# One row of edges in 32 gathered by one-row transfers from SyncE and ScalarE, and half the blocks of the last mix on TensorE

## What was changed

In both convolutions row 31 of every 32 (48 rows, `LONE_ROUNDS`) is no longer gathered by GpSimd. SyncE and ScalarE each read the numbers of 64 of its 128 edges' sources into registers, eight at a time, and start one transfer of 1 KB for each, into one of eight places of its own. The slot numbers that TensorE reads are computed accordingly in the layout. In the last stage the blocks are taken in three parts of 18, 36 and 44; pairs with even numbers stay on VectorE, pairs with odd numbers go to TensorE, which multiplies by diagonal matrices of the gates that ScalarE makes, and ScalarE copies the sum from PSUM.

```diff
+QUADRANT = 32
+LONE = SLOTS * QT - 1
+LONE_SLOTS = 8
+LONE_ROUNDS = columns_of(E_GNN) // (SLOTS * QT)
+HALF_P = P // 2
+TOGETHER = 8
 def issue_gathers(nc, pool, table, idx, got, s_got, s_free):
...
-        for j in range(QT):
+        for j in range(QT if g % SLOTS < SLOTS - 1 else QT - 1):
             nc.gpsimd.indirect_dma_start(
...
+class LoneRows:
...
+    def load_list(self, r):
+        self.eng.dma_start(self.listed[0:1, self.p0:self.p0 + HALF_P],
+                           self.src_rows[bass.ds(r * (SLOTS * QT) + LONE, 1), self.p0:self.p0 + HALF_P]).then_inc(self.s_list, 16)
...
+    def fetch(self, n, h):
+        at = self.p0 + n * TOGETHER
+        nodes = self.nc.values_load_multi_w_load_instructions(
+            self.listed[0:1, at:at + TOGETHER], engines=[self.engine], min_val=0, max_val=NP - 1,
...
+        for p, node in enumerate(nodes):
+            self.eng.dma_start(self.got[at + p:at + p + 1, LONE + h, :], self.table[bass.ds(node, 1), :]).then_inc(
+                self.s_row[n * TOGETHER // (HALF_P // 2)], 16)
...
+def pass_on(nc, sp, freed, lone, s_got, s_rows, s_mm, s_free, s_act):
+    def step(r, h, s, has_lone):
...
+        sp.wait_ge(s_got[s], r * each + each)
+        if s == SLOTS - 1 and has_lone:
+            sp.sem_inc(lone.s_pass)
+            lone.await_rows(r)
+            sp.wait_ge(s_act, r + 1)
         sp.sem_inc(s_rows)
         if done is not None:
             sp.wait_ge(s_mm, done)
             sp.sem_inc(s_free)
+        if has_lone:
+            if s == 0:
+                lone.await_list(r)
+                lone.fetch(0, h)
+            if s < SLOTS - 1:
+                lone.fetch(s + 1, h)
+            if s == SLOTS - 2 and more(r, 1, LONE_ROUNDS):
+                lone.load_list(r + 1)
...
+def lone_round(act, lone, r, h, s_free, s_act):
+    lone.await_list(r)
+    if past(r, LONE_SLOTS):
+        act.wait_ge(s_free, r * SLOTS - (LONE_SLOTS - 1) * SLOTS)
+        act.sem_inc(lone.s_pass)
+    for n in range(HALF_P // TOGETHER):
+        lone.fetch(n, h)
+    if more(r, 1, LONE_ROUNDS):
+        lone.load_list(r + 1)
+    lone.await_rows(r)
+    act.sem_inc(s_act)
...
-    parts = ((0, GATE_SPLIT), (GATE_SPLIT, NW))
+PARTS = ((0, 18), (18, 54), (54, NW))
...
+            @block.tensor
+            def _(pe):
+                for i, k in enumerate(by_pe):
+                    s = k % HELD
+                    pe.wait_ge(s_in[s], 32 * (k // HELD + 1))
+                    if i >= BANKS:
+                        pe.wait_ge(s_drain, i - BANKS + 1)
+                    for t in range(XT):
+                        nc.tensor.matmul(mixed[:, i % BANKS, t, :], c["ident"][:, :], res[:, s, t, :], start=True, stop=False)
+                        if t == 0:
+                            pe.wait_ge(s_diag, i + 1)
+                        for e in range(NE):
+                            m = nc.tensor.matmul(mixed[:, i % BANKS, t, :], diag[:, i % 2, t, e, :], y[:, s, t, e, :],
+                                                 start=False, stop=(e == NE - 1))
+                    m.then_inc(s_mix, 1)
...
+                    for t in range(XT):
+                        for e in range(NE):
+                            m = nc.scalar.activation(diag[:, i % 2, t, e, :], c["ident"][:, :], ACT.Copy,
+                                                     scale=gates[:, k * XT + t, e:e + 1])
...
+                    nc.scalar.copy(res[:, k % HELD, :, :], mixed[:, i % BANKS, :, :]).then_inc(s_drain, 1)
...
-                    while (k + 1) * XT <= hi:
-                        mix(k)
-                        k += 1
+                    dve.sem_inc(s_gates)
+                    for k in by_dve:
+                        if part_of[k] == n:
+                            mix(k)
```

More of the change, by code:

```diff
@@ L777, in lay_out @@
         row_n = step_i[0:1, :]
+        turn_n = step_f[0:1, :].bitcast(I32)
         passed = sb("passed", [P, sets])
@@ L876, in _ @@
                     dve.wait_ge(s_rowd, q + 1)
-                    me.did(v.tensor_scalar(win_row[0:1, at], ps[0:1, 3, 0:chunk], float(NW - 1), None, ALU.min))
+                    me.did(v.tensor_scalar(win_row[:, at], ps[QUADRANT:QUADRANT + 1, 3, 0:chunk], float(NW - 1), None, ALU.min))
                     me.link(v.tensor_tensor(row_of[:, :], ps[0:1, 2, 0:chunk], step_f[0:1, at], ALU.add))
@@ L883, in _ @@
                                        ALU.bitwise_and))
+                me.did(v.tensor_scalar(turn_n, row_n[:, :], LONE.bit_length(), LONE_SLOTS - 1, ALU.arith_shift_right, ALU.bitwise_and))
+                me.settle()
+                me.link(v.scalar_tensor_tensor(turn_n.rearrange("a (k j) -> a k j", j=QT), fed[:, :, 1:1 + QT], float(LONE), turn_n.rearrange("a (k j) -> a k j", j=QT),
+                                               ALU.is_equal, ALU.mult))
+                me.did(v.tensor_tensor(fed[:, :, 1:1 + QT], fed[:, :, 1:1 + QT], turn_n.rearrange("a (k j) -> a k j", j=QT), ALU.add))
                 last_of = row_n[:, :].rearrange("a (k j) -> a k j", j=QT)[:, :, QT - 1]
@@ L953, in issue_gathers, with octets, __init__, await_list @@
                 in_offset=bass.IndirectOffsetOnAxis(ap=idx[:, g * QT + j:g * QT + j + 1], axis=0)).then_inc(s_got[g % SLOTS], 16)
-def pass_on(nc, sp, freed, s_got, s_rows, s_mm, s_free):
-    def step(g, i, s, first, last):
+def octets(eng, body):
+    assert LONE_ROUNDS % LONE_SLOTS == 0
+    for h in range(LONE_SLOTS):
+        body(h, h)
+    with eng.Fori(1, LONE_ROUNDS // LONE_SLOTS - 1) as o:
+        for h in range(LONE_SLOTS):
+            body(o * LONE_SLOTS + h, h)
+    for h in range(LONE_SLOTS):
+        body(LONE_ROUNDS - LONE_SLOTS + h, h)
+class LoneRows:
+    def __init__(self, nc, eng, engine, sem, name, listed, p0, src_rows, table, got):
+        self.nc, self.eng, self.engine, self.listed, self.p0 = nc, eng, engine, listed, p0
+        self.src_rows, self.table, self.got = src_rows, table, got
+        self.s_list, self.s_pass = sem(name + "_list"), sem(name + "_pass")
+        self.s_row = [sem(name + "_row0"), sem(name + "_row1")]
+    def load_list(self, r):
+        self.eng.dma_start(self.listed[0:1, self.p0:self.p0 + HALF_P],
+                           self.src_rows[bass.ds(r * (SLOTS * QT) + LONE, 1), self.p0:self.p0 + HALF_P]).then_inc(self.s_list, 16)
+    def await_list(self, r):
+        self.eng.wait_ge(self.s_list, r * 16 + 16)
+        self.eng.sem_inc(self.s_pass)
+    def fetch(self, n, h):
+        at = self.p0 + n * TOGETHER
+        nodes = self.nc.values_load_multi_w_load_instructions(
+            self.listed[0:1, at:at + TOGETHER], engines=[self.engine], min_val=0, max_val=NP - 1,
+            skip_runtime_bounds_check_because="a source is a node, and the list's filling is node 0")[1]
+        for p, node in enumerate(nodes):
+            self.eng.dma_start(self.got[at + p:at + p + 1, LONE + h, :], self.table[bass.ds(node, 1), :]).then_inc(
+                self.s_row[n * TOGETHER // (HALF_P // 2)], 16)
+    def await_rows(self, r):
+        for s_row in self.s_row:
+            self.eng.wait_ge(s_row, r * (8 * HALF_P) + 8 * HALF_P)
+def pass_on(nc, sp, freed, lone, s_got, s_rows, s_mm, s_free, s_act):
+    def step(r, h, s, has_lone):
+        g = r * SLOTS + s
         done = None
@@ L961, in step @@
             done = sp.value_load(freed[0:1, bass.ds(g - 2, 1)], min_val=1, max_val=tiles_bound(E_GNN) // QT)
-        sp.wait_ge(s_got[s], i * (16 * QT) + 16 * QT)
+        each = 16 * (QT if s < SLOTS - 1 else QT - 1)
+        sp.wait_ge(s_got[s], r * each + each)
[3 more added lines that the diff above has]
+            sp.wait_ge(s_act, r + 1)
         sp.sem_inc(s_rows)
@@ L966, in step, with one_round @@
             sp.sem_inc(s_free)
-    rounds(sp, sets_bound(E_GNN) // SLOTS, step)
+        if has_lone:
[6 more added lines that the diff above has]
+                lone.load_list(r + 1)
+    lone.load_list(0)
+    def one_round(r, h):
+        for s in range(SLOTS):
+            step(r, h, s, True)
+    octets(sp, one_round)
+    for s in range(SLOTS):
+        step(LONE_ROUNDS, 0, s, False)
+def lone_round(act, lone, r, h, s_free, s_act):
[9 more added lines that the diff above has]
+    act.sem_inc(s_act)
 def row_slots(nc, feed, k):
@@ L974, in row_slots @@
     slots = nc.values_load_multi_w_load_instructions(
-        feed[0:1, bass.ds(at + 1, QT)], engines=[mybir.EngineType.PE], min_val=0, max_val=SLOTS * QT - 1,
-        skip_runtime_bounds_check_because="the row's number is masked to a slot")[1]
+        feed[0:1, bass.ds(at + 1, QT)], engines=[mybir.EngineType.PE], min_val=0, max_val=LONE + LONE_SLOTS - 1,
+        skip_runtime_bounds_check_because="a slot is made of masked parts of the row's number")[1]
     return needed, slots
@@ L981, with convolve @@
 COUNTED = (SR + CT * SLOTS // 2 - 1) // (CT * SLOTS // 2) * (CT * SLOTS // 2)
-def convolve(nc, c, ps, tag, table, Z, idx, lo_f, win_row, feed, freed, count):
```

(113 more changed lines are left out.)

## What the kernel has to compute

```python
def gcn_conv(x, W, b, src, dst, num_nodes):      # 12,500 nodes, 200,000 edges (sorted by dst), D = 256
    ...
    norm = dinv[src] * dinv[dst]
    xw = x @ W
    msg = xw[src] * norm[:, None]                # a gather of one row per edge
    out = jax.ops.segment_sum(msg, dst, num_segments=num_nodes)
    return out + b
...
h = gcn_conv(emb_weight, W1, b1, src, dst, N)
h = gcn_conv(h, W2, b2, src, dst, N)
...
topk_s, topk_i = jax.lax.top_k(scores, TOP_K)    # 4 experts, the best 2
w = jax.nn.softmax(topk_s, axis=-1)
out = jnp.zeros_like(x)
for ei in range(NUM_EXPERTS):
    g = jnp.where(topk_i == ei, w, 0.0).sum(-1)
    hh = jax.nn.gelu(x @ W1[ei] + b1[ei], approximate=False)
    out = out + g[..., None] * (hh @ W2[ei] + b2[ei])
...
x = x + out
```

## Where the time went without the edit

| | before |
|---|---|
| median of three runs | 6437.08 us |
| profiled execution, its own time | 6419.6 us |
| its span in the trace | 6417.6 us |
| PE busy | 4114.6 us (64%) |
| DVE busy | 3390.1 us (53%) |
| ACT busy | 567.8 us (9%) |
| POOL busy | 4330.1 us (67%) |
| first convolution, 281 to 2275 us: PE, DVE, POOL busy | 1162, 1175, 1515 us of 1994 |
| second convolution, 2425 to 4387 us: PE, DVE, POOL busy | 1198, 1211, 1482 us of 1962 |
| last stage, 6120 to 6418 us: PE, DVE, POOL busy | 0, 216, 95 us of 298 |
| granted clock in these three | 0.79, 0.79, 0.50 |

### Profiler output for the unedited kernel

The page is one execution under the profiler, slowest core; times in us unless marked ns, Lnnn a source line. Parts: engine busy times, 40 slices in busy tenths (PEclk is TensorE's granted clock), DMA queues, the critical chain, the costliest instruction groups (busy, mean ns, idle before and its releaser), DMA issues. The chain is left out here.

```text
span 6417.6 us, 69082 instructions
## 1 busy us (share of the span) xinstructions
PE 4114.6 (64%) x15903; PEld 3190.1 (50%) x15904; DVE 3390.1 (53%) x6770; ACT 567.8 (9%) x1348; POOL 4330.1 (67%) x4488
## 2 busy tenths in 40 slices
PE   0355555555665585556565666667789999999700
PEld 0134444444444464444444444445778888888600
DVE  4666555566655565566566666666712222222249
ACT  2000000000000010000000000001522222222200
POOL 6577777777777716777777777772077777777660
PEclk9977778888777897787778877888599999999855
DMA  3333333333333333333333333333622222222266
GB/s 112 118 109 103 103 104 105 103 104 103 104 112 104 105 93 105 105 105 105 105 105 105 105 105 105 105 105 85 201 77 67 67 59 67 75 64 61 62 244 252
DMA packets 361483, 677.19 MB, mean 106 GB/s; under 512 B 93645, under 2 KB 230612, under 8 KB 359873
## 3 DMA queue, kind: packets, MB, share of 16 engines
q0 software_dynamic: 193216, 430.42, 24.0%
q1 hardware_dynamic: 152298, 214.48, 9.9%
q10 hardware_dynamic: 15798, 30.41, 1.2%
HBM read 543.84 MB, written 132.75 MB: 105 GB/s over the span
## 5 line engine op out<-in xcount | busy, mean ns | idle before, releaser
L951 POOL DMA_INDIRECT v_got<-rows,gnn_idx x1568 | 1482.4, 945 | 629.0 <-issue 477.3
L951 POOL DMA_INDIRECT u_got<-rows,gnn_idx x1568 | 1514.3, 966 | 477.5 <-issue 477.5
L1366 PE MATMUL ps<-u_got,u_hot 128*128 x3328 | 1147.3, 506 | 834.0 <-issue 326.9
L1084 PE MATMUL ps<-v_got,v_hot 128*128 x3328 | 1135.8, 502 | 728.4 <-SPq L963 398.1
L1366 PEld LDWEIGHTS ps<-u_got,u_hot 128*128 128x128 f32 x3328 | 800.1, 252 | 1175.8 <-issue 1036.7
L1877 POOL DMA_INDIRECT a_got<-rows,ffn_idx x1122 | 1080.4, 963 | 341.9 <-issue 341.9
L1084 PEld LDWEIGHTS ps<-v_got,v_hot 128*128 128x128 f32 x3328 | 791.7, 249 | 998.1 <-issue 861.7
L1176 DVE TENSOR_TENSOR Z<-Z,ps 128x256 f32 x1664 | 698.5, 420 | 813.9 <-PE ps L1366 630.8
L1054 DVE TENSOR_TENSOR Z<-Z,ps 128x256 f32 x1664 | 698.8, 420 | 742.9 <-PE ps L1084 559.2
L1980 PE MATMUL ps<-a_xt,a_w 128*128 128x256 f32 x3136 | 703.4, 380 | 8.4 <-DMA a_b2r<-in_L_ffn_b 8.4
L1991 PE MATMUL ps<-a_w,a_hid 128*128 128x256 f32 x3136 | 700.8, 379 | 0.0
(11 more groups left out here) (396 smaller groups left out, 2463.0 us busy)
## 6 DMA issues: line engine op xcount, KB each, us to landing
made<-a_y SPq DMA_DIRECT2D x49, 1024.0 KB, 4.6
g_y<-made SPq DMA_DIRECT2D x49, 1024.0 KB, 8.4
u_got<-rows,gnn_idx POOLq DMA_INDIRECT x1568, 2.7
v_got<-rows,gnn_idx POOLq DMA_INDIRECT x1568, 2.7
a_got<-rows,ffn_idx POOLq DMA_INDIRECT x1122
places<-a_rows ACTq DMA_DIRECT2D x11, 1224.0 KB, 5.7
rows<-Z SPq DMA_DIRECT2D x7, 1792.0 KB, 12.2
rows<-Z SPq DMA_DIRECT2D x49, 256.0 KB, 2.2
```

Source lines behind the costliest of these rows:

```text
L951: nc.gpsimd.indirect_dma_start(out=got[:, g % SLOTS * QT + j, :], out_offset=None, in_=table, in_offset=bass.IndirectOffsetOnAxis(ap=idx[: ...
L1084: m = nc.tensor.matmul(part[:, s % 2, j, :], hot[:, s % 4, j, :], got[:, bass.ds(slots[j], 1), :], start=True, stop=True)
L1366: m = nc.tensor.matmul(part[:, k % 2, j, :], hot[:, k % 4, j, :], got[:, bass.ds(slots[j], 1), :], start=True, stop=True)
```

## Expected

GpSimd's gathers were taken to bound both convolutions. The sum was 6437 - 120 (convolutions) - 75 (last stage) + 7 (layout) = 6249 us, put at 6258 for small waits, between 6205 and 6440.

## On the chip

New time over old: 1.0182, so slower.

The changed kernel took 6552.75 us (four runs, 6550.49 to 6553.27) against 6437.27 us of before: ratio 1.0182, 95% interval 1.0164 to 1.0200. It is slower by 115 us, 1.8%.

What follows compares the result with a forecast made beforehand.

Steps and rivals of the forecast that it cites:

- GpSimd sets the pace of the convolutions before: Both convolutions: GpSimd issues 1,568 gathers, one every 1.27 and 1.25 us, with no wait in between other than issue.
- 120 us gained in the convolutions, because SyncE's round just fits into 38.8 us: Both convolutions: 48 gathers fewer save 60 us each; SyncE's 37 us round fits if reads overlap or issues near 0.43 us.
- The strongest way to slower: Convolutions: unhidden reads of 0.8 us make SyncE's round 43 us, each convolution 2,103 us, about 6,620 us; slower given 0.25.
- 75 us saved in the last stage: Last stage: half of VectorE's mixing steps go to TensorE and mixing begins about 39 us sooner, saving 75 us.
- 7 us more in the layout: Layout: the change adds about 7 us of one-partition work.

## Review

### Why the prediction was wrong

The forecast was 6258 us; the kernel took 6553. The main cause is that SyncE became the pace of both convolutions. A round is 32 rows of edges: GpSimd now gathers 31 of them, and SyncE and ScalarE fetch the other one, 64 one-row transfers each. SyncE's instructions for its 64 transfers and for passing on eight sets (four rows each) to TensorE, with its wait for TensorE in the same order, took 42.7 us a round, while GpSimd alone had done the round of 32 gathers in 40.0 us (40.7 in the first convolution). With half of SyncE's rows left out the kernel took 6245.7 us and the round 39.1; with half of ScalarE's left out, the same traffic less, it took 6556.0 and the round stayed at 42.7.

1. *GpSimd sets the pace of the convolutions before* was right: 1.25 to 1.27 us from gather to gather, and with half of SyncE's rows left out the round went to 39.1 us, near 31 x 1.25 = 38.8.

2. *120 us gained in the convolutions, because SyncE's round just fits into 38.8 us* is the step that failed: the first convolution lasted 80 us longer and the second 119. The prediction summed the round to 37 us before the reads of node numbers into registers, and let it fit if these overlap with the transfers or one transfer is issued every 0.43 us and not every 0.48. Against it stand SyncE's 2,079 us of the second convolution, divided by its 48 rounds:

| SyncE's round, us | predicted | measured |
|---|---|---|
| 64 one-row transfers | 31 (with the list) | 26.9 |
| eight reads of eight node numbers | nothing, if they overlap | 4.9 |
| passing on eight sets | 6 | 9.1 (with the list and loops) |
| wait for TensorE to be done with an older set | not in the sum | 2.4 |
| sum | 37 | 43.3 |

The transfers were cheaper than priced, 0.41 to 0.42 us each against 0.48, and still the round did not fit. The reads did not overlap: the trace has them one after the other with the transfers, 0.61 us each. SyncE's wait for TensorE, 101 and 118 us over a convolution, was left out. Passing on was mis-sized by 2 to 3 us; about 1.5 us of that is that SyncE's eight reads of the table that tells when a set is free got longer (median 268 ns before, 454 after), for a reason that no run shows. By this sum the reads alone are enough to break the fit: without their 4.9 us the measured 42.7 would be 37.8, below 38.8, whereas without most of the wait it was 40.9. That is an estimate, since no run did without the reads.

3. *The strongest way to slower* named this very mechanism, SyncE's own round of 43 us as the pace, and 6,620 us in all; measured were 42.7 us and 6,553. That the round agrees so closely is luck: it had the transfers 4 us and the reads 1.5 us too dear (its 0.8 us a read rests on no row that it shows; measured was 0.61), passing on 2 to 3 us too cheap and the wait for TensorE left out. It still deserved more than a chance of one in four: with a transfer issued every 0.43 us, as it hoped, the prediction's own terms add up to 28 + 6 + 6.4 = 40.4 us, above 38.8.

4. *The wait for TensorE* was the larger part of what was lost against before: with each set freed one set later, and nothing else changed, the round took 40.9 us and the kernel 6379.1, and the convolutions were 165 us shorter. They had lost 198, and had missed the forecast's gain by 318. 40.9 us is still above 40.0, so without this wait the transfer of work gains nothing either.

5. *75 us saved in the last stage* was right: 297.2 to 220.0 us, and 79 us (ratio 0.9877, interval 0.9860 to 0.9893) when this half of the change was made alone. Mixing began 44 us earlier in the stage (39 had been counted), and TensorE was busy for 117 us (about 108 had been counted at full clock). How much of the gain is the earlier start and how much the half of the steps that TensorE took over was not tested apart.

6. *7 us more in the layout* was of the right size: the first product started 4 us later.

### What to carry to other kernels

A queue that seems idle has to be priced by all its instructions, not by its transfers: here, in each round, one gather of 1.25 us on GpSimd was exchanged for 128 one-row transfers, with their reads 32 us of instructions on SyncE and 34 on ScalarE. What the kernel could gain was then bounded by the helper with the longer round, SyncE with its passing on besides, and not by GpSimd. An engine that hands on work to others should have a spare share, because each wait in its order also holds back what it issues behind it. Look at what it still waits for: SyncE, which had waited 1,686 us for gathers in the first convolution, waited 8 after the change and was the pace. Two independent changes are best timed apart: the last stage's 79 us were real and hidden behind a loss of 198.

### What the runs showed of the hardware

A plain transfer of one 1 KB row with an address from a register held SyncE's sequencer for 0.225 us; from one such transfer to the next it took 0.41 us. The issue of a larger transfer of the last stage (1 MB into `g_y`) took 0.36 us at least. Each one-row transfer left two packets in its queue, the row and one of 4 bytes. A read of eight numbers into registers took 0.53 us on SyncE and 0.83 us on ScalarE, a read of one 0.26 to 0.77 us. The Trainium skill, "DMA: Bandwidth & Descriptors", section "Latency and other measured facts", puts a floor of about 600 ns under a `tensor_load`; this case's trace, where the numbers are read from SBUF, does not agree, with 263 ns as the least for one number and 524 ns for eight on SyncE.

TensorE's granted clock in the second convolution was 0.79 before (1,198 us busy of 1,962) and 0.77 after (1,235 of 2,088). With half of SyncE's rows left out it was 0.80 (1,181 of 1,926), so the lower clock came with the slower round and went with it; nothing here shows it to be a cause.
